# Written-out edge bodies with gathers indexed straight from the resident table in a graph network kernel

## What was changed

The bodies of all passes are written out, 245 times, with constant waits and addresses, and the loops of four are gone. GpSimd indexes its gathers straight from the resident row numbers `row4` and, for each step, waits only until TensorE has used that step of the body before. The ring copies and ScalarE's one-hots are gone: VectorE makes all 17, as three operations over 6, 6 and 5 steps that compare and, in block 0, three more that multiply by the weight. VectorE's 18 tile numbers are read for the next body after step 11, into a second set of registers. The number of summed steps per PSUM sum (`JOIN`) is a constant, 1. The step tiles come in one row and are put in place by VectorE in the set-up. `gnn1` is changed like `gnn0`.

```diff
+JOIN = 1
 SLOTS = 17
-HALVES = ((0, 9), (9, 8))
+SUMS = SLOTS // JOIN
+PARTS = ((0, 6), (6, 6), (12, 5))
+TILES_AT = SUMS - 6
-AT_ONCE = 4
...
-def body_tiles(eng, c, i):
-
-    regs = c.regs[str(eng.engine)]
-    eng.reg_load(regs, c.body_row[0:1, ds(i * (SLOTS + 1), SLOTS + 1)])
+def body_tiles(eng, c, n):
+
+    regs = c.regs[n % 2]
+    eng.reg_load(regs, c.body_row[0:1, ds(n % NT * (SUMS + 1), SUMS + 1)])
     return [eng.snap(r, min_val=0, max_val=NT - 1) for r in regs]
...
-DVE_HOTS = (5, 4)
-ACT_HOTS = 4
-NEXT_HOTS = (((), (), (0,), (), (1,), (), (2,), (), (3,)),
-             ((), (), (0,), (1,), (), (2,), (3,), (4,)))
 class EdgeSum:
     def __init__(self, nc, c):
         self.nc, self.c = nc, c
         self.landed = [c.sem(f"message{s}_landed") for s in range(SLOTS)]
-        self.ring_ready, self.hot_ready, self.summed, self.added, self.away_ready, self.act_hot_ready = (
-            c.sem(n) for n in ("slots_copied", "hot_made", "steps_summed", "steps_added", "distances_made", "scalar_hot_made"))
-    def use(self, msg, hot, away, row_ring, meta_ring, rows, weighted):
-        self.msg, self.hot, self.away = msg, hot, away
-        self.row_ring, self.meta_ring, self.rows, self.weighted = row_ring, meta_ring, rows, weighted
-    def sums(self, s, phase):
-        return self.c.bank[4 + (s + phase * SLOTS) % SUM_SLOTS][:, 0:D]
-    def ring(self, act, i, n, h):
...
-    def scalar_hots(self, act, n, h):
...
+        self.hot_begun, self.hot_ready, self.summed, self.added = (
+            c.sem(n) for n in ("hot_begun", "hot_made", "steps_summed", "steps_added"))
+        self.tiles = None
+    def use(self, msg, hot, rows, weighted):
+        self.msg, self.hot, self.rows, self.weighted = msg, hot, rows, weighted
+    def sums(self, n, p):
+        return self.c.bank[4 + (n * SUMS + p) % SUM_SLOTS][:, 0:D]
     def gpsimd(self, pool, n, table):
-        for h, (s0, w) in enumerate(HALVES):
-            pool.wait_ge(self.ring_ready, n * 4 + (2 * h + 2))
-            gate(pool, self.c)
-            for u in range(w):
-                self.nc.gpsimd.indirect_dma_start(
-                    out=self.msg[:, s0 + u, :], out_offset=None, in_=table,
-                    in_offset=bass.IndirectOffsetOnAxis(ap=self.row_ring[:, h, u:u + 1], axis=0)).then_inc(self.landed[s0 + u], 16)
-    def one_hot(self, h, u):
...
     def begin_vector(self, dve, n):
-        dve.wait_ge(self.ring_ready, n * 4 + 2)
-        for u in range(DVE_HOTS[0]):
-            self.one_hot(0, u)
-    def vector(self, dve, tiles, n, phase, after, last=False):
-        for h, (s0, w) in enumerate(HALVES):
-            for u in range(w):
-                s = s0 + u
-                t = tiles[s]
-                dve.wait_ge(self.summed, n * SLOTS + (SLOTS + s + 1))
-                dve.wait_ge(self.added, n * SLOTS + (SLOTS + s))
-                at = self.c.agg[:, ds(t * D, D)]
-                self.nc.vector.tensor_tensor(at, at, self.sums(s, phase), ALU.add).then_inc(self.added, 1)
-                if not (last and h == 1):
-                    hots = NEXT_HOTS[h][u]
-                    if hots and hots[0] == 0:
-                        dve.wait_ge(self.ring_ready, n * 4 + (2 * h + 4))
-                    for k in hots:
-                        self.one_hot(1 - h, k)
+        for k in range(len(PARTS)):
+            self.begin_hots(dve, n, k)
+            self.end_hots(dve, n, k)
+        self.tiles = body_tiles(dve, self.c, n)
+    def vector(self, dve, n, after, last=False):
+        tiles = self.tiles
+        for p in range(SUMS):
+            dve.wait_ge(self.summed, n * SUMS + p + 1)
+            if n or p:
+                dve.wait_ge(self.added, n * SUMS + p)
+            at = self.c.agg[:, ds(tiles[p] * D, D)]
+            self.nc.vector.tensor_tensor(at, at, self.sums(n, p), ALU.add).then_inc(self.added, 1)
+            if not last:
+                for k, (s0, w) in enumerate(PARTS):
+                    if (s0 + w - 1) // JOIN == p:
+                        self.begin_hots(dve, n + 1, k)
+            for s in range(p * JOIN, (p + 1) * JOIN):
                 after(s)
-    def tensor(self, pe, n, phase, after):
+            if not last:
+                if p == TILES_AT:
+                    self.tiles = body_tiles(dve, self.c, n + 1)
+                for k, (s0, w) in enumerate(PARTS):
+                    if (s0 + w - 1) // JOIN == p:
+                        self.end_hots(dve, n + 1, k)
+    def tensor(self, pe, n, after):
         for s in range(SLOTS):
+            p = s // JOIN
+            for k, (s0, w) in enumerate(PARTS):
+                if s == s0:
+                    pe.wait_ge(self.hot_ready, n * len(PARTS) + k + 1)
+            if s % JOIN == 0 and n * SUMS + p >= SUM_SLOTS:
+                pe.wait_ge(self.added, n * SUMS + p - SUM_SLOTS + 1)
             pe.wait_ge(self.landed[s], n * 16 + 16)
-            h = 0 if s < HALF else 1
-            u = s - HALVES[h][0]
-            if u < DVE_HOTS[h]:
-                pe.wait_ge(self.hot_ready, n * sum(DVE_HOTS) + (h * DVE_HOTS[0] + u + 1))
-            else:
-                pe.wait_ge(self.act_hot_ready, n * 2 * ACT_HOTS + (h * ACT_HOTS + u - DVE_HOTS[h] + 1))
-            pe.wait_ge(self.added, n * SLOTS + (SLOTS + s - SUM_SLOTS + 1))
-            self.nc.tensor.matmul(self.sums(s, phase), self.hot[:, s, :], self.msg[:, s, :], start=True, stop=True).then_inc(self.summed, 1)
+            ins = self.nc.tensor.matmul(self.sums(n, p), self.hot[:, s, :], self.msg[:, s, :],
+                                        start=(s % JOIN == 0), stop=(s % JOIN == JOIN - 1))
+            if s % JOIN == JOIN - 1:
+                ins.then_inc(self.summed, 1)
             after(s)
-def each_body(eng, first, last, body):
...
             @block.scalar
...
-                    edges.scalar_hots(act, l * NT, 1)
                     work.scalar(act, 0, True, False)
-                    edges.ring(act, 1, l * NT + 1, 0)
-                    edges.scalar_hots(act, l * NT + 1, 0)
-                    edges.ring(act, 1, l * NT + 1, 1)
-
-                    def body(i, phase):
+                    for i in range(1, NT):
                         n = i + l * NT
                         t = ranked_tile(act, c, i - 1)
                         work.scalar(act, i, True, True)
                         post.exponential(act, n)
-                        edges.ring(act, i + 1, n + 1, 0)
-                        edges.scalar_hots(act, n, 1)
                         post.turned(act, n, t)
-                        edges.scalar_hots(act, n + 1, 0)
-                        post.way_out(act, n, 0)
-                        edges.ring(act, i + 1, n + 1, 1)
-                        post.way_out(act, n, 1)
-
-                    each_body(act, 1, NT, body)
+                        for j in range(2):
+                            post.way_out(act, n, j)
...
             @block.gpsimd
...
-                    each_body(pool, 0, NT, lambda i, phase: edges.gpsimd(pool, i + l * NT, c.tabs[l % 2]))
+                    for i in range(NT):
+                        edges.gpsimd(pool, i + l * NT, c.tabs[l % 2])
...
             @block.vector
...
-                    def body(i, phase):
+                    for i in range(1, NT):
                         n = i + l * NT
-                        tiles = body_tiles(dve, c, i)
-                        edges.vector(dve, tiles, n, phase + l * NT,
-                                     both(post.vector(dve, n, tiles[SLOTS], work.cols), work.vector(dve, i, True, True)))
-
-                    each_body(dve, 1, NT, body)
+                        edges.vector(dve, n, both(post.vector(dve, n, edges.tiles[SUMS], work.cols), work.vector(dve, i, True, True)))
...
-        c.regs = {str(e.engine): [e.alloc_register(f"tile{u}") for u in range(SLOTS + 1)] for e in (nc.vector,)}
+        c.regs = [[nc.vector.alloc_register(f"tile{n}_{u}") for u in range(SUMS + 1)] for n in range(2)]
```

More of the change, by code:

```diff
@@ L27 @@
 EPS = 1e-5
+JOIN = 1
 SLOTS = 17
-HALVES = ((0, 9), (9, 8))
-HALF = 9
+SUMS = SLOTS // JOIN
+PARTS = ((0, 6), (6, 6), (12, 5))
+TILES_AT = SUMS - 6
 STEPS = NT * SLOTS
 SUM_SLOTS = 4
-AT_ONCE = 4
-SB = -(-(STEPS + SLOTS) // P)
+SB = -(-STEPS // P)
 EP = 125
@@ L39 @@
 BIG = 1.0e30
-assert (E + NT * (P - 1)) // P <= STEPS and NG * GT == NT and EP * EC == E
+assert (E + NT * (JOIN * P - 1)) // P <= STEPS and NG * GT == NT and EP * EC == E
 class Ledger:
@@ L260, in edge_tables @@
         tile_i = sb("tile_i", [P, SB], I32)
+        step_row = sb("step_row", [1, STEPS], I32)
         rows = c.xn[:, 0:SB * 4 * P].bitcast(I32).rearrange("p (b n) -> p b n", b=SB)
@@ L279, in edge_tables @@
         rec_d = c.rec_d
-        s_in, s_rec, s_recd, s_gat, s_tl, s_tr = (sem(n) for n in (
-            "edges_in", "records_made", "records_stored", "records_gathered", "step_tiles_stored", "tile_row_loaded"))
+        s_in, s_rec, s_recd, s_gat, s_tl, s_row, s_tr = (sem(n) for n in (
```

(151 more changed lines are left out.)

22 lines of the change are left out of this document (2 added, 20 removed).

## What the kernel has to compute

```python
def _layernorm(x, axis=-1, eps=1e-05): ...

    def _rgcn_layer(X, W, root, bias, gamma, beta, src, dst, etype, inv_deg):
        h = jnp.einsum('ni,rio->rno', X, W)
        msg = h[etype, src] * inv_deg[:, None]
        agg = jax.ops.segment_sum(msg, dst, num_segments=X.shape[0])
        out = agg + X @ root + bias
        mu = jnp.mean(out, axis=-1, keepdims=True)
        var = jnp.mean(jnp.square(out - mu), axis=-1, keepdims=True)
        out = (out - mu) * jax.lax.rsqrt(var + EPS) * gamma + beta
        out = jax.nn.elu(out)
        return out + X
    ...
    def _L1_gnn_ref(h, weight, gamma, beta, src, dst, rel):
        all_h = jnp.einsum('ni,rio->nro', h, weight)
        msg = all_h[src, rel]
        agg = jax.ops.segment_sum(msg, dst, num_segments=h.shape[0])
        ...
    xn = _layernorm(x, axis=-1)
    x = x + _L0_gnn_ref(xn, ...) + _L0_mix_ref(xn[None], ...)[0]
    x = x + _L0_ffn_ref(_layernorm(x, axis=-1)[None], ...)[0]
    xn = _layernorm(x, axis=-1)
    x = x + _L1_gnn_ref(xn, ...) + _L1_mix_ref(xn[None], ...)[0]
    x = x + _L1_ffn_ref(_layernorm(x, axis=-1)[None], ...)[0]
    return x
```

## The kernel as it stood

| | us |
|---|---|
| median of 3 timed runs | 8136.87 |
| their lowest and highest | 8130.45, 8153.14 |
| span of the profiled execution | 10023.0 |
| busy in it: TensorE, VectorE, GpSimd, ScalarE | 5916.0, 4244.2, 4208.7, 2864.4 |

### Its profile

The page is one execution under the profiler, slowest core; times in us unless marked ns, Lnnn a source line. Parts: engine busy times, 40 slices in busy tenths (PEclk is TensorE's granted clock), DMA queues, the critical chain, the costliest instruction groups (busy, mean ns, idle before and its releaser), DMA issues. The chain is left out here.

```text
span 10023.0 us, 108434 instructions
## 1 busy us (share of the span) xinstructions
PE 5916.0 (59%) x17886; PEld 3613.9 (36%) x17886; DVE 4244.2 (42%) x14584; ACT 2864.4 (29%) x8012; POOL 4208.7 (42%) x4288
## 2 busy tenths in 40 slices
PE   0676666656666666666654455486684444444368
PEld 0333333333443433344432222254343333333245
DVE  6134444444555545555544444423434333333422
ACT  0233333333333334444422222221122222221122
POOL 0045555545555545555555555400004444442311
PEclk9887778777777778888866666698796666667689
DMA  1433333333333333333332222200242222221000
GB/s 58 152 112 100 94 96 98 95 106 104 102 102 105 105 103 106 103 104 101 105 112 77 80 80 78 76 0 0 94 133 71 65 69 63 64 65 35 1 18 18
DMA packets 479373, 814.03 MB, mean 81 GB/s; under 512 B 88659, under 2 KB 343207, under 8 KB 478715
## 3 DMA queue, kind: packets, MB, share of 16 engines
q0 software_dynamic: 200480, 548.02, 19.4%
q1 hardware_dynamic: 278488, 262.51, 7.9%
HBM read 614.04 MB, written 196.16 MB: 81 GB/s over the span
## 5 line engine op out<-in xcount | busy, mean ns | idle before, releaser
L537 POOL DMA_INDIRECT gnn_msg<-tables,gnn_row_ring x4165 | 3986.1, 957 | 3934.9 <-ACT gnn_meta_ring L503 2309.4
L585 PE MATMUL bank<-gnn_msg,gnn_hot 128*128 128x256 f32 x8330 | 3200.0, 509 | 2783.6 <-DVE sums L566 1650.7
L585 PEld LDWEIGHTS bank<-gnn_msg,gnn_hot 128*128 128x128 f32 x8330 | 1810.5, 243 | 4141.7 <-DVE sums L566 2324.7
L566 DVE TENSOR_TENSOR sums<-sums,bank 128x256 f32 x4165 | 1744.7, 419 | 3103.8 <-issue 1507.2
L701 PE MATMUL bank<-gnn_w,residual 128*128 128x512 f32 x1176 | 644.6, 632 | 37.1 <-DVE sums L669 27.1
L527 ACT ACTIVATE gnn_hot<-gnn_away,gnn_meta_ring 128x128 f32<-128x128 f32 x1568 | 646.1, 483 | 50.0 <-remote 3.4
L515 ACT ACTIVATE gnn_away<-iota,gnn_meta_ring 128x128 f32<-128x128 f32 x1960 | 625.9, 391 | 29.4 <-DMA residual<-in_L_mix_b_dram 13.6
L546 DVE TENSOR_SCALAR gnn_hot<-iota,gnn_meta_ring 128x128 f32<-128x128 f32 x1764 | 615.7, 349 | 15.1 <-issue 8.5
L134 POOL TENSOR_TENSOR ve<-mv,eps 128x7 f32<-128x7 f32 x35 | 7.1, 204 | 1354.2 <-DVE mv L128 1206.1
L675 ACT ACTIVATE gnn_own<-gnn_own 128x256 f32<-128x256 f32 x196 | 81.6, 416 | 1351.8 <-DVE gnn_own L655 1339.0
L502 ACT COPY gnn_row_ring<-row 128x9 int32 (+1 forms) x490 | 94.1, 192 | 1057.3 <-PE bank L585 688.8
(11 more groups left out here) (392 smaller groups left out, 6690.7 us busy)
## 6 DMA issues: line engine op xcount, KB each, us to landing
tables<-residual SPq DMA_DIRECT2D x294, 256.0 KB
gnn_msg<-tables,gnn_row_ring POOLq DMA_INDIRECT x4165
tables<-sums SPq DMA_DIRECT2D x98, 512.0 KB, 2.9
tables<-gnn_msg SPq DMA_DIRECT2D x98, 256.0 KB, 2.1
residual<-first_norm_columns SPq DMA_DIRECT2D x98, 128.0 KB
first_norm<-state SPq DMA_DIRECT2D x1, 6272.0 KB, 22.5
first_rows<-residual SPq DMA_DIRECT2D x1, 6272.0 KB, 39.1
residual<-first_norm SPq DMA_DIRECT2D x49, 128.0 KB
```

The source lines that it names most:

```text
L537: self.nc.gpsimd.indirect_dma_start(out=self.msg[:, s0 + u, :], out_offset=None, in_=table, in_offset=bass.IndirectOffsetOnAxis(ap=self.ro ...
L566: self.nc.vector.tensor_tensor(at, at, self.sums(s, phase), ALU.add).then_inc(self.added, 1)
L585: self.nc.tensor.matmul(self.sums(s, phase), self.hot[:, s, :], self.msg[:, s, :], start=True, stop=True).then_inc(self.summed, 1)
```

## Measured

New time over old: 0.9933, so faster.

The changed kernel takes 8088.42 us (8081.68 to 8102.27, 4 runs) against 8145.01 us (8130.45 to 8161.12, 4 runs): ratio 0.9933, 95% interval 0.9913 to 0.9953. It is faster, by 57 us; 7640 us was forecast, between 7150 and 8060.

What follows compares the result with a forecast made beforehand. GpSimd's gathers were taken to pace the edge passes; of 2309 us of ring-copy waits, less 1886 us of profile excess, 423 us remained, giving 7714 us. With a little more for loop counters and reckoned waits: 7640 us, between 7150 and 8060.

Steps and rivals of the forecast that it cites:

- faster, 0.86: Whole kernel: chance 0.86 that the change makes it faster, against 0.04 for within 0.3% and 0.10 for slower.
- GpSimd paces the passes: Edge passes: GpSimd sets the pace, 1.25 us a gather with its gap, so a body of 17 takes at least 21.25 us.
- a gather would rarely be held by TensorE: Edge passes after the change: a gather waits for TensorE's same step one body, some 21 us of gathers, earlier; this rarely holds it.
- 2309 - 1886 = 423 us are left to gain: GpSimd's ring-copy waits, 2309 us: if the profile's whole 1886 us excess lies in them, 423 us can be gained, giving 7714 us.
- a little more: Whole kernel: a gain slightly above 423 us, from 7714 to 7640 us, since loop counters and reckoned waits vanish too.
- The price of a gather, taken as fixed at 0.957 us: GpSimd in the edge passes: a gather costs 0.957 us, plus a gap of mostly 0.30 us.
- up to 4.0 us more a weighted body: VectorE, 17 one-hots instead of 9: at most 7.1 us against 3.1 us; its 18 us a body still fit under 21.25.
- The slower case: VectorE, with uncounted register loads, already paces timed runs: 4.0 us x 196 weighted bodies make 8920 us; chance of slower 0.10.
- Loop counters vanish as well: Loops over bodies: loop counters and reckoned waits disappear, part of a little more gain beyond 423 us; no separate size given.
- Passes 0 to 2 may gain less: Passes 0 to 2: TensorE, 19 us a body, comes close to the 21.25 us floor, so less gain than pass 3 and block 1.
- The 29.3 us that the forecast took for a body: Body length before the change, used to turn VectorE's busy 967 us in 2000 us into some 14 us a body.

## Review

### Why the direction was right and the size wrong

**What set the time.** The kernel became 57 us faster (8145 to 8088 us) because two large effects nearly cancel. Writing out the bodies gained 165 us: with that alone the kernel took 7982 us. Indexing the gathers straight from the resident row numbers, the part that the forecast was built on, gained 16 us more (7966 us), about as much as the measurement is uncertain. The rest of the change without its wide operations, that is VectorE making all 17 one-hots one by one and reading its tile numbers ahead, gained another 36 us (7930 us). Making the one-hots six or five at a time instead took 158 us back, to 8088 us. That the forecast had the direction right (faster, 0.86) was luck: the gain comes from the loops, to which it gave a few words, and all the rest of the change made the kernel slower, by 8088 - 7982 = 106 us.

**GpSimd paces the passes: right.** After the change it does nothing in them but gather: 4231.8 us of gathers and 1309.3 us of short pauses make up the whole 5541 us of the five passes. The forecast also expected that a gather would rarely be held by TensorE. The profile puts 1325 of the pauses down to TensorE, but these are 0.34 us in the mean, hardly longer than the usual 0.30 us.

**"2309 - 1886 = 423 us are left to gain": this step failed.** The profiled execution of before was 1886 us longer than the timed runs, and the forecast took that excess off the 2309 us that GpSimd waits there for ring copies. Mistrusting the profile was sound: with the loops gone and all else as it was, the profiled span agrees with the timed runs and GpSimd waits 294 us, not 2309 us, for the ring copies. But what is left of the waits was booked as gain, with "a little more" on top. With the bodies written out, taking these waits away gained 16 us: half of the 294 us stood in the third pass, where the wait for the copy only turned into one for TensorE. Nor did the forecast ask how fast GpSimd could go at best. The trace of before had that floor. It shows 10023 - 7445 = 2578 us outside the passes; 4165 gathers of 0.957 us with a pause of 0.30 us make 5235 us, together 7813 us, if the time outside stays. The forecast of 7640 us lay below what its own pace for GpSimd, 1.25 us a gather, allows.

**The price of a gather, taken as fixed at 0.957 us: this was the missing term.** Gathers went from 957 to 1016 ns, 4231.8 - 3986.1 = 246 us. By an estimate from the profile, a timed run of before spent about 8145 - 2578 = 5567 us in the passes, 3986 us of them gathering and 1581 us pausing and waiting. After, pauses and waits are 1309 us: 272 us freed, and 246 us given back as longer gathers. The cause is VectorE's wide operations, which compare or multiply for five or six one-hots at once and read two operands in SBUF: of the 292 us that the gathers of the changed kernel take beyond 0.946 us each, 256 us fall to those that begin while a wide operation runs. With single one-hots of one SBUF operand and per-row scalars, VectorE's time for them is about the same (1151 against 1205 us), the gathers fall to 965 ns, and the kernel takes 7930 us, 158 us less than the changed one. The Trainium skill, "SBUF — State Buffer", section "SBUF: two separate sides", says that VectorE and GpSimd share a port pair, which a VectorE operation with two SBUF inputs can hold against a GpSimd operation that reads SBUF, for its whole length. The gathers of 1.56 and 1.73 us beside wide compares of 0.82 and 0.95 us agree with that. Operations on 128 columns, with two SBUF operands still, fit it less simply: compares left the gathers of block 1 at 0.955 us in the mean, while a gather that began with six multiplies in a row lasted 2.11 us, as if held by all six. Why the two differ stays open.

**VectorE's own load, "up to 4.0 us more a weighted body", fits under the floor: right.** The one-hots cost 5.5 us instead of 3.1 us and VectorE is busy for 3912 of the 5541 us. The forecast counted what VectorE spends, not what its operations do to the engine that sets the pace. The slower case that it named, VectorE setting the pace, did not come.

**"Loop counters vanish as well": right in sign, and by far too small.** It was the largest gain. With 16 bodies to a loop instead of 4, and the counter arithmetic kept, the kernel took 8044 us: about 2.3 us for each of the 45 turns saved. Of the 165 us, 105 are thus shown to go with turns. Of the rest, the profiled executions put 18 us on the bodies behind the turns left and 39 us on the other bodies, where the arithmetic is the likely cause, though no run tests it alone.

**"Passes 0 to 2 may gain less" than the other two, as TensorE comes close to GpSimd's floor there: right in part.** In the third pass over the edges GpSimd still waited for TensorE after the ring was gone (244 us with the old one-hots, in a pass of 1173 us where the others took 1042 to 1068 us). After the whole change the five passes take 1097 to 1137 us; what each gained in a timed run can't be told from the stretched profile of before. The 29.3 us that the forecast took for a body of these passes is a little low: they last 1455.7 to 1481.4 us there, 29.7 to 30.2 us for each of 49 bodies, which changes nothing in the argument.

### What to carry to other kernels

Before booking a wait as gain, work out how fast the pacing engine could go without it, and add what lies outside the stage: a forecast below that sum needs a reason of its own. Where a profiled span lies far above the timed runs, its waits can't be summed, not even in what is left after taking the excess off (2309 us of waits here, 294 us in a profile that was not stretched). And an operation moved off the critical engine's path can still lengthen that engine's own instructions: look at the mean of one, not only at the idle time.

### What the runs showed that was not expected

- A gather of 128 rows, 0.95 us on GpSimd, lasted 1.56 and 1.73 us beside VectorE compares of 640 and 768 columns with both operands in SBUF, and 2.11 us beside six multiplies of 128 columns in a row; beside six one-operand compares it stayed at 0.94 and 0.95. It matters when it begins: in the first 0.4 us of a wide operation it lasts 1.51 us in the mean, shortly ahead of a wide compare 0.95 us in the median.
- A turn of a hardware loop over four engines cost some 2.3 us of a timed run here, as a mean over five passes. It is not the same everywhere: with 16 bodies to a loop the last pass of block 0 and the pass of block 1 lost only 3.0 and 0.1 us in all against the bodies written out.
- The profile of the loops of four is 1886 us longer than the timed runs; with loops of 16, and nearly as many instructions (106889 against 108434), the span is 8034.1 us against 8044.49 us timed. Why loops of four stretch the profile stays open.
